# Layer 2's attention with masking, own-head product and subtraction on GpSimd, scaling and a second exponential on ScalarE, and TensorE's work in pieces

**Profile.** One profiled execution on the slowest core, in us unless ns is written; L12 is line 12 of the kernel. 1 busy time (PEld: TensorE's weight loads), 2 busy tenths in 40 slices (PEclk: granted clock), 3 DMA queues, 4 the chain that ended last, 5 costly groups with the idle time before them and its releaser, 6 DMA issues. The chain is left out here.

```text
span 2977.0 us, 38118 instructions
## 1 busy us (share of the span) xinstructions
PE 2121.1 (71%) x14652; PEld 1426.3 (48%) x14652; DVE 1743.6 (59%) x3530; ACT 761.1 (26%) x1560; POOL 112.6 (4%) x332
## 2 busy tenths in 40 slices
PE   5666671974888888544462996994878888867948
PEld 5665651753454444343342563882333333446636
DVE  2333346636656656454346544555998999967556
ACT  1121112210444545101010332232421413113213
POOL 2000000000010000000000320000000000000000
PEclk9855575885678868555555555995555555558968
DMA  2001001000000000000000000003000000000000
GB/s 79 35 1 36 35 13 45 1 1 1 1 1 1 1 1 1 0 0 0 0 1 0 1 1 1 1 1 75 12 6 0 12 1 1 0 1 1 1 1 9
DMA packets 15476, 28.34 MB, mean 10 GB/s; under 512 B 7755, under 2 KB 13634, under 8 KB 14548
## 3 DMA queue, kind: packets, MB, share of 16 engines
q1 hardware_dynamic: 14787, 25.87, 3.4%
q0 software_dynamic: 512, 0.03, 0.0%
HBM read 22.95 MB, written 2.95 MB: 9 GB/s over the span
## 5 line engine op out<-in xcount | busy, mean ns | idle before, releaser
L1946 DVE TENSOR_REDUCE l2a_score<-ps 128x96 f32<-128x1536 f32 (+2 forms) x252 | 391.8, 1597 | 59.8 <-PE ps L1858 34.7
L1855 PE MATMUL ps<-l2a_moving,l2a_steady 60*128 60x512 bf16 x684 | 243.4, 613 | 57.5 <-ACT l2a_moving L2045 26.9
L631 ACT ACTIVATE l0f_probs_t<-ps 96x384 f32<-96x384 f32 x336 | 159.9, 489 | 168.2 <-PE ps L559 113.0
L716 DVE TENSOR_REDUCE l0f_neg_max<-ps 96x1 f32<-96x288 f32 (+4 forms) x240 | 129.2, 552 | 113.0 <-PE ps L539 105.0
L539 PE MATMUL ps<-l0f_kT,l0f_qT 96*96 96x288 bf16 (+4 forms) x448 | 138.6, 351 | 4.6 <-DVE l0f_neg_half L716 4.6
L559 PE MATMUL ps<-l0f_qT,l0f_kT 99*96 99x384 bf16 x336 | 132.9, 405 | 11.6 <-DVE l0f_qT L623 9.7
L1899 PEld LDWEIGHTS ps<-l2a_v,l2a_weightT 128*128 128x128 f32 (+3 forms) x400 | 93.4, 321 | 39.8 <-issue 32.5
L1899 PE MATMUL ps<-l2a_v,l2a_weightT 128*128 128x64 f32 (+3 forms) x400 | 109.7, 433 | 0.0
L536 PE MATMUL ps<-mask,ident 96*96 96x96 bf16 (+2 forms) x304 | 82.9, 273 | 34.9 <-DVE l0f_neg_max L716 18.3
L1876 PE MATMUL ps<-pack_w,l2a_weight 128*128 128x128 f32 x200 | 62.3, 436 | 55.4 <-DVE l2a_weight L1963 47.6
L2010 ACT ACTIVATE l2a_powers<-l2a_best,l2a_neg_max 128x8 f32<-128x8 f32 x72 | 21.6, 300 | 311.4 <-DVE l2a_neg_max L1968 311.4
(11 more groups left out here) (671 smaller groups left out, 4773.9 us busy)
## 6 DMA issues: line engine op xcount, KB each, us to landing
fno_mixw<-in_fw_mix SPq DMA_DIRECT2D x4, 2304.0 KB, 7.8
txt_weights<-in_pack_up SPq DMA_DIRECT2D x2, 1294.0 KB, 12.1
l_parts<-l2p_split SPq DMA_DIRECT2D x8, 216.0 KB, 5.0
l_loose_q<-l_parts SPq DMA_DIRECT2D x24, 72.0 KB, 2.6
l_loose<-l_parts SPq DMA_DIRECT2D x8, 216.0 KB
l_loose<-in_c_sum_moving SPq DMA_DIRECT2D x1, 936.0 KB
l_loose<-in_c_sum_moving SPq DMA_DIRECT2D x1, 864.0 KB
pack_w<-in_pack_w SPq DMA_DIRECT2D x1, 752.0 KB, 4.8
```

The costliest lines, as they stand in the source:

```text
L631: act.activation(probs_t[:, j % (2 * G), :, :], ps[0:Q, 4 + j % 2, 0:E * Q].rearrange("p (e n) -> p e n", e=E), ACT.Exp).then_inc(probs_re ...
L716: dve.tensor_reduce(out, src, AX.X, ALU.max, negate=True).then_inc(reduced, 1)
L1855: mm = pe.matmul(dst, steady[rows_p, b % 2, 128 * t:128 * t + 128], moving[rows_p, b % 2, 512 * u:512 * u + 512], start=True, stop=(u < t))
L1946: dve.tensor_reduce(score[:, i % 3, R * u0:R * u1], src, AX.X, ALU.max).then_inc(reduced, 1)
```

**Starting point.**

- median of 3 runs: 2982.39 us (2978.28 to 2987.96)
- profiled execution: 2978.85 us, span 2977.0 us
- busy over the span: PE 2121.1 us, DVE 1743.6 us, ACT 761.1 us, POOL 112.6 us
- this attention: first maximum starts, last exponential starts: 2072.5 us, 2620.8 us
- in 2100 to 2600 us, of each 50 us: DVE 42.66 to 48.93 busy, PE 36.58 to 47.98
- POOL in 2040 to 2640 us: 0.00 us
- granted TensorE clock in 2040 to 2640 us: 0.50

**Computes.**

```python
B, T, d = x.shape
dh = d // H                      # H = 4, d = 64
k = min(TOP_K, T)                # TOP_K = 8
Q = (x @ Wq.T).reshape(B, T, H, dh).transpose(0, 2, 1, 3)
K = (x @ Wk.T).reshape(B, T, H, dh).transpose(0, 2, 1, 3)
V = (x @ Wv.T).reshape(B, T, H, dh).transpose(0, 2, 1, 3)
scores = jnp.max(Q[:, :, :, None, :] + K[:, :, None, :, :], axis=-1)
causal_mask = jnp.triu(jnp.ones((T, T), dtype=bool), 1)
scores = jnp.where(causal_mask[None, None], -jnp.inf, scores)
topk_vals, topk_idx = jax.lax.top_k(scores, k)
attn = jax.nn.softmax(topk_vals, axis=-1)
Vg = jnp.take_along_axis(V[:, :, None, :, :], topk_idx[..., None], axis=3)
ctx = jnp.einsum('bhtk,bhtkd->bhtd', attn, Vg)
ctx = ctx.transpose(0, 2, 1, 3).reshape(B, T, d)
return ctx @ Wo.T
```

**Patch.** The mask matmul of each item is left out; GpSimd adds the mask to the last 32 scores instead. VectorE's product of mask and exponential becomes a second exponential on ScalarE, of the scores with the 8 best replaced, and a subtraction on GpSimd. The negated maximum moves from VectorE to ScalarE, and the reciprocal is taken once for three items. The scaling with it moves to ScalarE and the own-head product to GpSimd. TensorE's other tasks are cut into transposes by twos and products by threes, dealt out evenly behind the chunks of sums, and the selection is issued a step later. Scores have four buffers instead of three. Keys are placed one block at a time instead of three, queries in two halves, and for batches 2 and 3 the placing begins earlier and is spread over more steps. The constants of the mask matmul are replaced by one 128 x 32 table.

```diff
+            def others_of(step):
+                out = []
+                for x in turns(step):
+                    if x[0] == "weights":
+                        n = min(chunks_of(items[x[1]][1]) - 4 * x[2], 4)
+                        out += [("turn", x, 4 * x[2] + k, 4 * x[2] + min(k + 2, n)) for k in range(0, n, 2)]
+                    else:
+                        out.append(("turn", x, 0, 0))
+                later = out[2:]
+                out = out[:2]
+                for i in (step - PICK - 1, step - PICK):
+                    if 0 <= i < n_items and (i % NT == NT - 1) == (i == step - PICK):
+                        out.insert(len(out[:2]) if i == step - PICK else 1, ("select", i))
+                i = step - PRODUCT
+                if 0 <= i < n_items:
+                    n = chunks_of(items[i][1])
+                    out += [("product", i, k, min(k + 3, n)) for k in range(0, n, 3)]
+                out += later
+                return out
...
                             mm = pe.matmul(dst, steady[rows_p, b % 2, 128 * t:128 * t + 128],
-                                           moving[rows_p, b % 2, 512 * u:512 * u + 512], start=True, stop=(u < t))
-                            if u == t:
-                                mm = pe.matmul(dst, mask_s[:, :], mask_m[:, :], start=False, stop=True)
...
                     def select(i):
                         t = items[i][1]
                         half, at = t // 9, D + R * (t % 9)
                         pe.wait_ge(picked_ready, i + 1)
+                        pe.wait_ge(scaled_ready, i + 1 if i % NT == NT - 1 else i + 2)
                         pe.matmul(ps[D * half:D * half + D, 7, at:at + R], picked[:, i % 2, :], w["own_query"][:, :],
                                   start=True, stop=True).then_inc(selected, 1)
...
-                        for c in range(max(n_chunks, len(others))):
+                        for c in range(max(n_chunks, 1)):
                             if c < n_chunks:
                                 sums(step, c)
-                            if c < len(others):
-                                others[c]()
+                            for kind, *which in others[len(others) * c // max(n_chunks, 1):len(others) * (c + 1) // max(n_chunks, 1)]:
+                                if kind == "turn":
+                                    turn_round(*which)
...
+                @block.gpsimd
+                def _(pool):
+                    def own(i):
+                        pool.wait_ge(scaled_ready, i + 1)
+                        if i >= 2:
+                            pool.wait_ge(selected, i - 1)
+                        pool.tensor_tensor(picked[:, i % 2, :], scaled[:, i % 2, :], w["own_head"][:, :], ALU.mult)\
+                            .then_inc(picked_ready, 1)
+                    def mask(i):
+                        t = items[i][1]
+                        pool.wait_ge(reduced, first_chunk[i + 1])
+                        last = score[:, i % 4, R * t:R * t + R]
+                        pool.tensor_tensor(last, last, score_mask[:, :], ALU.add).then_inc(masked, 1)
+                    def weigh(i):
+                        pool.wait_ge(powers_ready, i + 1)
+                        pool.wait_ge(rest_ready, i + 1)
+                        e = weight[:, i % 4, 0:wide_of(i)]
+                        pool.tensor_tensor(e, e, rest[:, i % 2, 0:wide_of(i)], ALU.subtract).then_inc(weighed, 1)
+                    for step in range(N_STEPS):
+                        if 0 <= step - PICK < n_items:
+                            own(step - PICK)
+                        if step < n_items:
+                            mask(step)
+                        if 1 <= step <= n_items:
+                            weigh(step - 1)
...
                     def find(i):
-                        dve.wait_ge(reduced, first_chunk[i + 1])
+                        dve.wait_ge(masked, i + 1)
                         if i >= 4:
-                            dve.wait_ge(powers_ready, i - 3)
+                            dve.wait_ge(shift_ready, i - 3)
                             dve.wait_ge(totals_ready, i - 3)
-                        dve.max(best[:, i % 4, :], score[:, i % 3, 0:wide_of(i)]).then_inc(best_ready, 1)
-                    def weigh(i):
-                        dve.wait_ge(totals_ready, i + 1)
-                        if i >= 8:
-                            dve.wait_ge(picked_ready, i - 7)
-                        dve.reciprocal(inverse[:, i % 8:i % 8 + 1], total[:, i % 4:i % 4 + 1]).then_inc(inverse_ready, 1)
-                        dve.wait_ge(powers_ready, i + 1)
-                        dve.wait_ge(replaced, i + 1)
-                        e = weight[:, i % 4, 0:wide_of(i)]
-                        dve.scalar_tensor_tensor(e, taken[:, i % 2, 0:wide_of(i)], 2 * NEG, e, ALU.is_le, ALU.mult)\
-                           .then_inc(weighed, 1)
+                        dve.max(best[:, i % 4, :], score[:, i % 4, 0:wide_of(i)]).then_inc(best_ready, 1)
+                    def invert(i):
+                        n = i // TRIO
+                        dve.wait_ge(totals_ready, TRIO * (n + 1))
+                        if n >= 3:
+                            dve.wait_ge(scaled_ready, TRIO * (n - 2))
+                        dve.reciprocal(inverse[:, n % 3, :], total[:, n % 3, :]).then_inc(inverse_ready, 1)
...
                     def replace(i):
                         dve.wait_ge(best_ready, i + 1)
-                        dve.tensor_scalar(neg_max[:, i % 4:i % 4 + 1], best[:, i % 4, 0:1], -1.0, None, ALU.mult)\
-                           .then_inc(shift_ready, 1)
                         if i >= 2:
-                            dve.wait_ge(weighed, i - 1)
-                        dve.match_replace(taken[:, i % 2, 0:wide_of(i)], best[:, i % 4, :], score[:, i % 3, 0:wide_of(i)],
+                            dve.wait_ge(rest_ready, i - 1)
+                        dve.match_replace(taken[:, i % 2, 0:wide_of(i)], best[:, i % 4, :], score[:, i % 4, 0:wide_of(i)],
                                           3 * NEG).then_inc(replaced, 1)
-                    def pick(i):
-                        dve.wait_ge(product_ready, i + 1)
-                        dve.wait_ge(inverse_ready, i + 1)
-                        if i >= 2:
-                            dve.wait_ge(selected, i - 1)
-                        dve.scalar_tensor_tensor(picked[:, i % 2, :], ps[:, 7, 0:D], inverse[:, i % 8:i % 8 + 1],
-                                                 w["own_head"][:, :], ALU.mult, ALU.mult).then_inc(picked_ready, 1)
...
+                        if 0 <= step - PRODUCT < n_items and (step - PRODUCT) % TRIO == 0:
+                            invert(step - PRODUCT)
                         if 1 <= step <= n_items:
                             find(step - 1)
-                        if 2 <= step <= n_items + 1:
-                            weigh(step - 2)
                         if 1 <= step <= n_items:
                             replace(step - 1)
...
                     def exps(i):
+                        shift = neg_max[:, i % 4:i % 4 + 1]
+                        act.wait_ge(best_ready, i + 1)
+                        act.activation(shift, best[:, i % 4, 0:1], ACT.Copy, scale=-1.0).then_inc(shift_ready, 1)
                         act.wait_ge(shift_ready, i + 1)
                         if i >= 1:
                             act.wait_ge(totals_ready, i)
-                        if i >= 4:
-                            act.wait_ge(inverse_ready, i - 3)
-                        act.activation(powers[:, :], best[:, i % 4, :], ACT.Exp, bias=neg_max[:, i % 4:i % 4 + 1],
-                                       accum_out=total[:, i % 4:i % 4 + 1]).then_inc(totals_ready, 1)
+                        if i >= 3 * TRIO:
+                            act.wait_ge(inverse_ready, i // TRIO - 2)
+                        act.activation(powers[:, :], best[:, i % 4, :], ACT.Exp, bias=shift,
+                                       accum_out=total[:, i // TRIO % 3, i % TRIO:i % TRIO + 1]).then_inc(totals_ready, 1)
                         if i >= 4:
                             act.wait_ge(turned, last_round(i - 4) + 1)
-                        act.activation(weight[:, i % 4, 0:wide_of(i)], score[:, i % 3, 0:wide_of(i)], ACT.Exp,
-                                       bias=neg_max[:, i % 4:i % 4 + 1]).then_inc(powers_ready, 1)
+                        act.activation(weight[:, i % 4, 0:wide_of(i)], score[:, i % 4, 0:wide_of(i)], ACT.Exp,
+                                       bias=shift).then_inc(powers_ready, 1)
+                    def rest_exps(i):
+                        act.wait_ge(replaced, i + 1)
+                        if i >= 2:
+                            act.wait_ge(weighed, i - 1)
+                        act.activation(rest[:, i % 2, 0:wide_of(i)], taken[:, i % 2, 0:wide_of(i)], ACT.Exp,
```

(130 more changed lines are left out.)

24 lines of the change are left out of this document (9 added, 15 removed).

**Effect.** The edit saved 1.3% of the run time.

The changed kernel took 2945.65 us (median of 4 runs, 2940.05 to 2956.92), the kernel before 2985.18 us (4 runs, 2978.28 to 2995.15): ratio 0.987, 95% interval 0.9828 to 0.9911, or 39.5 us faster.

A forecast was written before the change was run, and what follows sets the result against it. VectorE was taken to bound layer 2's attention. Savings of 49 us (VectorE's work), 17 us (waits for sums) and 3 us (start), less 3 us of new waits, made 66 us: 2982 to 2916 us, range 2893 to 2950.

The forecast's parts named there:

- the 49 us counted for VectorE: Layer 2's attention: four groups leaving VectorE, 70 us of durations in 264 instructions, were to save about 49 us wall time.
- the 17 us counted for the two parts of TensorE: VectorE's waits for TensorE's sums: a little under a third, 17 us, was to go with evenly dealt pieces.
- The start: Start of layer 2's attention: half the queries and one block of keys suffice, shortening the gap by some 3 us.
- There VectorE sets the pace: Layer 2's attention, some 548 us: VectorE, with maxima of 391.8 us, bounds it, so savings there count in full.
- lies beside the path: Work added to GpSimd (1.6 us of a step of over 7) and ScalarE (about 1 us a step) costs no time.
- The term for waits: VectorE's waits in layer 2's attention, 34.7 us for mask matmuls and 23.7 us for other sums: 17 us saved.
- a few microseconds: New waits between engines in layer 2's attention, mostly at short tiles, were to give back 3 us.
- half its time free: ScalarE in layer 2's attention was to absorb a second exponential and two small operations, about 1 us a step.
- The strongest way to the other side: VectorE stalls for GpSimd's 1.6 us in 72 steps through shared memory: 115 us, ending near 3031 us; slower: 0.06.
- 4 ns a column: GpSimd's cost from a 96 x 96 operation of 382 ns, giving 1.2 us for a subtraction of 304 columns on average.

**Why the prediction was right in its direction and not in its reason.**

**The main cause.** The kernel became faster because TensorE's other work no longer holds back the sums of query and key that VectorE takes its maxima of, not because VectorE has less to do. Done alone in the kernel before, cutting TensorE's transposes and products into pieces between the chunks of sums took the attention's *stretch*, the time from the clearing of its weights to the next layer's first square in one profiled execution, from 576.1 to 556.5 us; leaving out the mask matmul as well took it to 539.8 us, ratio 0.9898 (0.9855 to 0.9941). The whole change has 540.1 us and 0.987 (0.9828 to 0.9911). All that moved from VectorE to ScalarE and GpSimd, 40.6 us of busy time, brought nothing on balance, together with the rest by which these two kernels differ (a fourth score buffer, the selection a step later, the earlier placing, which shortened the start from 14.3 to 11.9 us). By the whole times, the two parts of TensorE brought about 32 us (2979.2 to 2947.6 us).

**What was right.** The forecast was 66 us faster, 2916 us with a range of 2893 to 2950 us; measured were 2945.65 us, 39.5 us faster than the kernel before beside it, near the end of the range. That it fell inside is luck in part: the 49 us counted for VectorE brought nothing, and the 17 us counted for the two parts of TensorE were 36.3. The start was sized well: 3 us were forecast, and from the clearing of the weights to the first maximum it took 11.9 us instead of 14.7.

**The step that failed: "There VectorE sets the pace", so that what is taken from it is saved in full, while what is added elsewhere "lies beside the path".** The prediction took 49 us of the 66 from VectorE's lighter load. Its busy time did fall, by 40.6 us (the removed instructions overlapped their neighbours by some 0.11 us each, not 0.08: 69.4 us of durations, 264 fewer instructions). With TensorE's tasks left whole, though, this lighter load and the missing mask matmul together shortened the stretch by just 4.2 us, and VectorE's waits for sums rose from 58.4 to 91.8 us. With the largest moved piece, the product of mask and exponential, put back on VectorE, the stretch was even 8.3 us shorter than in the full change, 531.8 us. VectorE came near to setting the pace only once TensorE's two parts were done and nothing had left it: then it was busy over 19 of 20 us nearly throughout.

**The term for waits was mis-sized.** From the pieces and the missing matmul 17 us were expected; the two together measured 36.3 us, 19.6 for the pieces and 16.7 for the mask. The 58.4 us that VectorE waits for sums were named, but held to be a third recoverable, from one window in which TensorE was 48 of 50 us busy. Some 12 us of them are the start of the stage. With the pieces alone 34.7 us were left, and without the mask matmul as well 20.2 us: TensorE's order had made 23.7 us and its mask matmuls 14.5. A product of up to five chunks had stood between two chunks of sums, and VectorE has only two chunks in store. The 34.7 us that the prediction put down to the mask matmuls are the waits for each item's last chunk, which a mask matmul ends; the matmul's own share is smaller.

**The new waits were "a few microseconds" in the forecast.** TensorE's in-order program now waited 52.4 us for ScalarE's scaling, which stood behind the second exponential and the placing of keys. With nothing altered but the order, the placing ahead of the first exponential and the second one a step later, that wait was 4.3 us and the stretch 529.4 us, 10.7 us less. The whole time doesn't confirm these 10.7 us: its ratio to the kernel before was 0.9871, against 0.987 of the full change. ScalarE had "half its time free", and still has, 233.6 us busy of 540.1: what counts was when in a step its result came.

The Trainium skill ("Perfetto Trace Analysis", Optimizing Scalar/DVE Operations) says that with a saturated VectorE, offloading some work to ScalarE or GpSimd may make sense. In this case VectorE was busy 505.7 of 576.1 us, and offloading 40.6 us of it did not pay; TensorE then waited 52.4 us for a result of ScalarE, which had taken part of the work.

**The strongest way to the other side did not happen.** Had VectorE stood still for GpSimd's work, 115 us would have been lost. GpSimd was busy 98.9 us, and VectorE's instructions kept their lengths: maxima 391.8 us before and 391.7 after, the search for the eight best 33.6 and 33.2, the replacement 33.0 and 33.0. The Trainium skill ("SBUF — State Buffer", Who interferes with whom) says that a VectorE instruction with at most one input in SBUF, outside the two-port modes, does not contend with GpSimd. The trace agrees for these three kinds. The product of mask and exponential, with two inputs in SBUF, took 454 ns on average before and 466 ns when it was put back on VectorE beside GpSimd's other work.

**What stays open.** What limits the best of these kernels at 529.4 us isn't settled: VectorE was busy 464.9 us of it and TensorE 437.3 us. That VectorE's relief would pay once no other engine holds up the selection is suggested by 529.4 against 539.8 us, but these two kernels differ in more than that, and their whole times don't tell them apart. Open, too, is how the 19.6 us of the pieces divide between cutting the tasks and dealing them out over the step.

**What to carry to other kernels.**

When the engine that looks full also waits for another one in small pieces, try the order of the other engine's work first: here pieces between the sums were worth 19.6 us with no work removed, while without them 40 us taken from the full engine, and the mask matmuls from the other, were worth 4 us together. Before work is moved to an engine with free time, look at what its program has ahead of the result that an in-order consumer waits for. To judge a part of 1%, measure between two marks around it: the nearly unchanged rest of this program moved by up to 23.6 us between executions. Then check what the marks show against the whole times, which here separate the large steps and not the last 10 us.

**What the runs showed of the hardware.**

GpSimd's f32 operations on two inputs were cheaper than the 4 ns a column that the forecast read from one size. The subtraction in the changed kernel, smallest and largest form:

```profile
L1986 POOL TENSOR_TENSOR l2a_weight<-l2a_weight,l2a_rest 128x576 f32<-128x576 f32 x4 | 5.6, 1399 | 10.1 <-ACT l2a_rest L2073 10.1
...
L1986 POOL TENSOR_TENSOR l2a_weight<-l2a_weight,l2a_rest 128x32 f32<-128x32 f32 x4 | 1.0, 252 | 5.7 <-ACT l2a_rest L2073 5.7
```

That is (1399 - 252) / 544 = 2.1 ns a column and about 185 ns besides, 827 ns on average instead of the estimated 1.2 us. One small operation was dearer on ScalarE than where it came from: the negated maximum of one column took 203 ns there and 146 ns on VectorE.
